# Sinkhorn attention in a ViT tower: making the first x of a group ahead of its last low parts

## The edit

The three operations of `split(row_sums...)`, which VectorE did at the very end of a phase, are done in the last cycle in front of the low parts of the last head. VectorE waits for ScalarE's exponentials (`k_exp`) before them, which the wait for the high parts had covered until now. TensorE's first product of a group waits for the low parts on their own counter `k_built`, since `first_x` no longer stands behind them.

```diff
@@ multiply (TensorE)
                 if a == 0 and i == 0:
                     after(pe, first_x, G + 1)
+                    after(pe, k_built, (G + 1) * GH)
                 elif a == 0:
                     after(pe, x_new[0], G * YOUNG + i)
@@ phase (VectorE)
                             normalise(G - 3, mine, GH - 1, t - 1)
                         if f == 1 and fin:
                             normalise(G - 2, new, b - 2, t_fin)
+                    if i == CYCLES - 1 and build:
+                        after(dve, k_exp, (G + 2) * (GH * TB))
+                        split(row_sums[new][:, :, :], new, first_steps, G + 1, first_x)
                     if c == 4 and build:
                         low_parts(G, new, b)
                     if c == 4 and 0 <= 2 * (G - LARGEST_FROM) + f < PIECES:
                         largest(2 * (G - LARGEST_FROM) + f)
                     if c == 4 and 0 <= 2 * (G - SPLIT_FROM) + f < PIECES:
                         low_of(2 * (G - SPLIT_FROM) + f)
-                if build:
-                    split(row_sums[new][:, :, :], new, first_steps, G + 1, first_x)
```

## The computation

```python
def _sot(q):                       # q: 12 heads of 512 tokens x 16
    qn = q / (jnp.linalg.norm(q, axis=-1, keepdims=True) + 1e-08)
    C = 1.0 - jnp.einsum('bhnd,bhmd->bhnm', qn, qn)
    C = jnp.where(eye, DIAG_VAL, C)
    log_K = -C / OT_REG
    log_v = jnp.zeros(q.shape[:2] + (N,), dtype=q.dtype)
    for _ in range(SINKHORN_ITERS):
        log_u = log_marg - jax.nn.logsumexp(log_K + log_v[..., None, :], axis=-1)
        log_v = log_marg - jax.nn.logsumexp(log_K + log_u[..., :, None], axis=-2)
    log_T = log_u[..., :, None] + log_K + log_v[..., None, :]
    z = jnp.exp(log_T)
    z = z / jnp.max(z, axis=(-2, -1), keepdims=True)
    return jnp.where(eye, 1.0, z)
attn = jax.nn.softmax(_sot(q) * scale, axis=-1)
out = jnp.einsum('bhnm,bhmd->bhnd', attn, v)
```

## Where the time went without the edit

| | us |
|---|---|
| median of 3 runs | 4948.91 |
| lowest and highest | 4929.03, 4949.96 |
| profiled execution, own time | 4951.83 |
| span of the profile | 4949.8 |
| TensorE matmuls busy (PE) | 4509.5 (91%) |
| VectorE busy (DVE) | 3790.9 (77%) |
| ScalarE busy (ACT) | 3104.7 (63%) |
| matmuls of `multiply` (L699), 58368 | 1694.2, idle before them 44.1 |
| `low_parts` (L1003), 192 | 439.3, idle before them 66.5 |

### One profiled run, no edit

One profiled execution on the slowest core, in us unless ns is written; L12 is line 12 of the kernel. 1 busy time (PEld: TensorE's weight loads), 2 busy tenths in 40 slices (PEclk: granted clock), 3 DMA queues, 4 the chain that ended last, 5 costly groups with the idle time before them and its releaser, 6 DMA issues. The chain is left out here.

```text
span 4949.8 us, 191559 instructions
## 1 busy us (share of the span) xinstructions
PE 4509.5 (91%) x84325; PEld 3619.3 (73%) x84326; DVE 3790.9 (77%) x8677; ACT 3104.7 (63%) x4620; POOL 309.8 (6%) x347
## 2 busy tenths in 40 slices
PE   5999999975899999999999999999999879599992
PEld 3777777742588888888888888888888745277771
DVE  8999999944488888888888888888888746355556
ACT  4777777732566666666666666666666325377776
POOL 0000000000000000000000000000000005433331
PEclk9999999997899999999999999999999979699996
DMA  1001000023001111111121112100000024322224
GB/s 65 29 31 38 28 28 28 17 94 82 25 16 34 29 34 33 30 28 23 38 46 37 39 42 53 27 23 17 17 18 13 7 90 161 129 67 69 69 68 163
DMA packets 190199, 232.93 MB, mean 47 GB/s; under 512 B 81024, under 2 KB 159104, under 8 KB 187328
## 3 DMA queue, kind: packets, MB, share of 16 engines
q1 hardware_dynamic: 175872, 189.76, 14.2%
q0 software_dynamic: 13632, 32.66, 1.8%
HBM read 144.09 MB, written 78.25 MB: 45 GB/s over the span
## 5 line engine op out<-in xcount | busy, mean ns | idle before, releaser
L699 PE MATMUL y_ps<-k_sb,x_sb 128*12 128x256 f16 x58368 | 1694.2, 273 | 44.1 <-DVE x_sb L958 29.7
L699 PEld LDWEIGHTS y_ps<-k_sb,x_sb 128*12 128x12 bf16 x58368 | 1457.4, 88 | 184.0 <-DVE x_sb L958 38.2
L830 ACT ACTIVATE y_sb<-y_ps 128x256 f32<-128x256 f32 x912 | 347.4, 381 | 675.7 <-PE y_ps L699 675.7
L839 ACT ACTIVATE k_new<-cos,k_bias 128x512 f32<-128x512 f32 x768 | 520.3, 682 | 172.5 <-PE cos L726 172.5
L709 PEld LDWEIGHTS turned_x<-rows_in,y_sb 128*128 128x128 f32 x3648 | 471.3, 191 | 101.9 <-issue 51.8
L988 DVE CUSTOM_DVE_ANT_0 plan<-plan,u_rows,v_last 128x512 f32<-128x512 f32 x768 | 535.9, 745 | 8.2 <-issue 0.6
L257 PE MATMUL acc<-w_hl,feat_h 128*128 128x384 f16 x2688 | 455.4, 327 | 87.5 <-ACT feat_h L242 87.5
L709 PE MATMUL turned_x<-rows_in,y_sb 128*128 128x16 f32 x3648 | 513.6, 258 | 8.4 <-ACT y_sb L830 8.3
L1003 DVE TENSOR_TENSOR k_sb<-k_new,k_sb 128x2048 f16<-128x2048 f32 x192 | 439.3, 2288 | 66.5 <-ACT k_sb L847 62.4
L853 ACT ACTIVATE plan<-plan,p_bias,p_scale 128x1024 f32<-128x1024 f32 x384 | 464.5, 1238 | 12.2 <-DVE p_scale L999 12.2
L977 DVE TENSOR_TENSOR plan<-k_sb 128x1024 f32<-128x1024 f16 x384 | 467.7, 1218 | 0.0
(11 more groups left out here) (259 smaller groups left out, 7122.1 us busy)
## 6 DMA issues: line engine op xcount, KB each, us to landing
x_in_sb<-expert_rows SPq DMA_DIRECT2D x39, 528.0 KB
xt<-in_x_dram SPq DMA_DIRECT2D x16, 1280.0 KB, 6.0
q_left<-q_parts SPq DMA_DIRECT2D x192, 64.0 KB, 3.9
q_right<-q_parts SPq DMA_DIRECT2D x192, 64.0 KB, 4.0
raw<-in_w_dram SPq DMA_DIRECT2D x24, 384.0 KB, 4.4
w<-w_halves SPq DMA_DIRECT2D x16, 576.0 KB, 7.4
w<-expert_results SPq DMA_DIRECT2D x24, 384.0 KB, 5.9
v_parts<-v_sb SPq DMA_DIRECT2D x16, 408.0 KB, 2.4
```

What stands on the lines that cost most here:

```text
L699: last = nc.tensor.matmul(y[a][32 * c:32 * c + XW, :, :], high[:, j, XW * h:XW * (h + 1)], k_sb[s][:, h, :, at:at + P], start=(h == 0 and ...
L830: nc.scalar.activation(y_sb[a][:, :, :], y[a][:, :, :], ACT.Copy).then_inc(rows_read[a], 1)
L839: nc.scalar.activation(k_new[h % 2][:, c, :], cos[:, c % 2, :], ACT.Exp, bias=k_bias[:, 0:1], scale=1.0 / (REG * Q_SCALE ** 2), accum_out= ...
```

## Expected

The prediction took TensorE to set the time, at granted clock 1.00 (2.4 GHz), so only its idle time could be won: 4948.9 − 18.6 − 0.7 + 2 = 4931.6 us, predicted as 4932 us, between 4918 and 4946.

## Measured

Change in run time: -0.35%.

The changed kernel takes 4927.78 us in the median of 20 runs (4913.65 to 4946.71), the kernel before 4946.27 us in 20 runs alongside (4929.03 to 4955.65). The ratio is 0.9965, with a 95% interval of 0.9955 to 0.9976, which is 12 to 22 us less. It is a small but real gain, within half a per cent. A ratio is estimated from the runs of both kernels and need not be the exact quotient of the two medians. One run of the kernel before, beside the doubled pieces further down, took 10634.59 us; the ratios leave it out, and without it the median of 4946.17 us given there would be 4944.08 us.

What follows compares the result with a forecast made beforehand.

Steps and rivals of the forecast that it cites:

- within 0.5%: Outcome class for the whole kernel's time, given chance 0.80, against 0.17 for faster by over 0.5% and 0.03 for slower.
- The main cause: At group boundaries TensorE waits for the first x behind a weight piece on VectorE: 28 waits, 18.6 us, all removed.
- TensorE bounds the stage, and only its idle time can be won: From 3200 to 3900 us TensorE is busy 699.33 of 700 us, so only its idle time can be gained.
- The three operations fit into VectorE's 0.71 us of idle time: Before the last low part, 0.70 us of operations fill VectorE's idle time, delaying the low part at most 0.1 us.
- 28 × 0.66 = 18.6 us: At the 28 boundaries ending with a weight piece, TensorE's waits for the first x go, saving 18.6 us.
- About 0.7 us at the first group, and an added wait that is already satisfied: First group, uncovered by older products, gains about 0.7 us once; TensorE's one added wait is already satisfied.
- nothing to win where no piece stands: In phases without a weight piece, x is ready about 0.9 us earlier, before TensorE asks, so no gain.
- 2 us taken back by later waits: After VectorE and ScalarE follow the earlier TensorE, later waits take back 2 us of the gain.
- The way to a slower time: TensorE's other idle gaps grow, 28 boundaries each costing 1.0 us more than they save: 4977 us; slower had chance 0.03.

## Looking back

### Why the prediction was right, and where its terms were off

The prediction was 4932 us (4918 to 4946) and "within 0.5%", the result 4927.78 us. The gain was forecast at 17.3 us and measured at 18.5 us (12 to 22). The sum also started from 4948.9 us, where 20 runs of the kernel before gave 4946.27, so most of the 4 us by which it was off is the starting point.

**The main cause.** In the kernel before, VectorE computed the low part of the last head, then one piece of expert weights (about 0.9 us), and only then the first x of the new group; TensorE stood idle for it, 28 times for 18.6 us. The change puts the first x ahead of both. The length of a phase, taken at the shortest of its kind to leave out TensorE's stray gaps, shows the gain: phases with a piece fell from 55.16 to 54.46 us (`largest`) and from 55.24 to 54.46 us (`low_of`), which is 20.7 us in 28 phases; phases without a piece stayed at 54.47 us. It is the piece that mattered there: with the first x moved past the piece only, still behind the low part, the kernel took 4930.78 us (ratio 0.9950, 0.9930 to 0.9969), and those phases 54.47 us.

**TensorE bounds the stage, and only its idle time can be won.** Right. VectorE has room: with the last piece of those phases computed twice, the changed kernel took 4922.82 us (ratio 0.9953 to the kernel before) and kept its phases of 54.46 us.

**The three operations fit into VectorE's 0.71 us of idle time.** Right in its size: the low part starts 0.96 us after `v_last` with and without them. But at the boundaries with a piece this was no condition for the gain. The kernel that left the idle time empty gained as much there, because without the piece in between the first x was ready in time from its old side of the low part as well.

**28 × 0.66 = 18.6 us.** Right in its mechanism, a little small (the product is 18.5, the profile's own total 18.6): the phases give 0.70 and 0.78 us each, 20.7 us. The idle time shown before a matmul is counted from the modelled end of the ones ahead, while in the changed kernel the product starts 0.07 us before that end (2067.82 + 0.62 − 2068.37). Start to start gives the full price, 1.25 − 0.55 = 0.70 us.

**About 0.7 us at the first group, and an added wait that is already satisfied.** Both were off a little. TensorE's wait before the first product of all fell by 0.5 us, from 3.56 to 3.04 us, and it now ends with the low part: the added wait is the last to be met there, as also at the ends of the next two phases. These two, which have no piece, waited for the first x too (1.10 and 0.87 us) and now wait 0.58 and 0.36 us for the low part. Of the prediction's step "nothing to win where no piece stands" this is the exception: 1.0 us that it left out. Here it is the filled idle time of VectorE that pays, as the three waits stayed at 3.56, 1.10 and 0.87 us when the first x was moved past the piece only.

**2 us taken back by later waits.** Open. Nothing in the shortest phases shows it. Phases and early waits add up to 20.7 + 1.5 = 22.2 us, the medians of the whole program fell by 18.5 us, with an interval of 12 to 22 us; that leaves room for the 2 us and doesn't prove them. The 47 phases of the two profiled executions are 21.8 us apart, near the 21.2 us expected of them, but that this is so close is in part luck: with nothing added to the kernel before but the wait, the same sum came out 9.2 us lower.

**Nothing to win where no piece stands.** Right in the steady part: with the first x early only in the phases without a piece, their length stayed at 54.47 us and the 28 waits at 18.6 us. The runs of that kernel were nevertheless 9 us below the kernel before in the median (ratio 0.9977, 0.9960 to 0.9994), and a kernel with the added wait alone was level (0.9995, 0.9983 to 1.0007). Of the 9 us, 1.5 us is the early boundaries, and in the profiled execution 1.6 us lies where the products behind one wait kept the full clock, which they didn't in the kernel before; for the rest no cause was found. It does not touch the main cause, which stands on phase lengths.

**The way to a slower time**, other idle gaps of TensorE growing by 1 us at each boundary, did not happen: the idle gaps ahead of its products that the profile puts down to no releaser were 13.9 us from 1400 to 3600 us before and 11.8 us after.

### What to carry to other kernels

When a stage is bound by one engine, look in the helper's queue for work that nobody waits for and that stands ahead of an operand that the bound engine is about to ask for; moving the operand ahead gains about the wait, here 0.70 to 0.78 us at each of the 28 boundaries where such work stood, and 1.5 us in all at three boundaries without it. A doubled filler tells quickly whether it is on the path: it was costly in one order and free in the other. Read a gain of 0.4% from the length of repeated phases, where it shows as 0.70 us of 55.16, rather than from single times, which scattered by 27 us in the kernel before.

### What the runs showed of the hardware

The price of a wait of TensorE was not linear in its length. The waits of 0.63 us were followed by products at full clock (two in 3.67 us). Of the 28 waits of 1.47 to 1.63 us, with the piece doubled in the kernel before, 23 were followed by a granted clock of 0.50, 1.2 GHz, and the two products took 5.2 to 5.3 us; after the other five, one of 1.49 us among them, they took 3.67 us. The 25 us of longer waits thus brought 38 us of slower products with them, and the kernel took 42 to 65 us more. The same shows at a wait of 1.56 us that every one of these kernels has once, in phase 17: in the kernel before, the products behind it took 4.99 us at a granted clock of 0.50, and 3.67 us at 1.00 in the kernel with the first x early only in the phases without a piece. That the clock gate of TensorE has just two states, half and full, is also what the Trainium skill states in TensorE: Matmul & The Clock Gate, Part 1 (K is binary); on this one core the 0.50 and 1.00 of these rows agree.

A product that did not wait started 0.07 us ahead of the modelled end of the matmuls before it (2068.37 against 2067.82 + 0.62), so that the idle time in the timeline understates a wait by about that much: 0.63 us shown, 0.70 us lost.
